# Decoder layer on 8 cores: turned attention removed, score rows packed at 77, GELU and second residual held in PSUM, GpSimd out of the hidden layer, eight warm-up products

## The chip, the cores and the metric

One Trainium2 chip, 8 NeuronCores, no traffic between them. Each core takes 2 of the 16 sequences. The time is device microseconds of the slowest core, input loads and output stores included. Engines are named PE (TensorE), DVE (VectorE), ACT (ScalarE), POOL (GpSimd) and SP (SyncE, which issues all DMAs).

## The reference

All shapes are fixed: x is (16, 256, 256), the context (16, 77, 256), 16 heads of 16.

```python
scores = einsum('bid,bjd->bij', x, x); attn = softmax(scores, axis=1)
x = layernorm(x + einsum('bij,bjd->bid', attn, x))              # stage A
Q, K, V = x @ w_q.T, ctx @ w_k.T, ctx @ w_v.T                   # 16 heads
attn = softmax(where(mask, -1e9, Q K^T / 4))                    # (b, h, 256, 77)
x = layernorm(x + (attn V) @ w_o.T + b_o)                       # stage B
light = feed_forward(x, light_*)                                # 256 -> 128 -> 256
routed_out = feed_forward(x[sel_idx], heavy_*)                  # 256 -> 1024 -> 256
x = layernorm(x + light + scatter(routed_out))                  # stage C
# feed_forward(x) = gelu(rms_norm(x, gamma) @ w1 + b1) @ w2 + b2; all 256 tokens are selected
```

Light and heavy run as one layer with 1152 hidden columns, 9 blocks of 128.

## The kernel before, in words

A core has 4 tiles of 128 tokens, t = 0..3 (two per sequence). Every engine runs one list of calls written out by hand; the lists meet only through semaphores, and beside the ones that a call needs, PE's list has waits of its own between calls, which guard the reuse of the 8 PSUM banks. The tables `TURN_BANKS`, `UP_BANKS` and so on give the bank of each product.

Stage A: `a_score` (PE), `a_row_max` (DVE), `a_exponentials` (ACT), `a_diag` (DVE, adds the residual into the attention matrix), `a_context` (PE), then `statistics`, `moments`, `args` (DVE), `power` (POOL) and `a_norm` (DVE), which gives `x1`. PE begins with `WARM_UP` products of 128x512 bf16 that need no data.

Stage B, per tile: `turn_x1`, `query`, `score` (PE); `mask_scores` and `row_maxima` (DVE, two halves of 8 heads); `shift` (POOL, subtract the row maximum); `exponentials` (ACT) into `probs`, in which each head has `STRIDE` = 80 columns; `turn_probs` (PE, 10 transposes) and `copy_pt` (ACT or DVE) into `pT`; `attend` (PE). The values are laid out along the same columns once (`spread_v`, `mask_v`, giving `vbd`).

- Tiles 0 and 1: ten products against `vbd`, whose extra column is the sum of the exponentials; then `inverse_sums` and `normalise` (DVE), `turn_att` (PE), `high_att` (copy), `project_out` (PE).
- Tiles 2 and 3 (`FIRST_TURNED`): DVE sums the exponentials (`sums`, `invert`), POOL scales the probabilities (`scale`), and `attend_turned` makes the attention output already transposed, in products of 32 columns of `v_packed`, so there is no `turn_att`.

`b_residual` (DVE) adds `res_b` into SBUF; statistics and `rms_norm` read it there and give `xn`; `b_norm` (ACT) gives `x2`. After `turn_xn`, the layer runs in split fp32r numbers: each operand is a high part and a low part, and each product takes three matmuls. For hidden block n (18 in all, 9 per sequence): `up(n)` (6 matmuls), `gelu(n)` (ACT, PSUM into `hid_f`, a ring of 4), `high_hidden(n)` (ACT or DVE), `low_hidden(n)` (13 of 18 on POOL, 5 on DVE), `down(n)` (6 matmuls). `low_w1` and `low_w2` make the weights' low parts. `c_residual`, statistics and `c_norm` end a tile, and SP stores it.

Of the kernel before, what the change touches and what calls it, by code (L numbers as in the profile page):

```python
# [27 lines left out]

STRIDE = 80
# [19 lines left out]
WARM_UP = 6  # L49
# [5 lines left out]

CHUNK_HEADS = [range(c * P // STRIDE, (min((c + 1) * P, HK) - 1) // STRIDE + 1) for c in range(KC)]

WINDOW = [r.start // 2 * 2 for r in CHUNK_HEADS]
SLOTS = 4
SPREAD_CHUNKS = [range(c, min(c + 4, KC)) for c in range(0, KC, 4)]  # L60

CYCLE = STRIDE - DK + P
FILL_CHUNKS = [range(gr * KC // 2 + first, gr * KC // 2 + last) for gr in range(GROUPS) for first, last in ((0, 3), (3, 5))]
# [6 lines left out]
A_CTX_BANKS = (5, 6, 7, 0)  # L70
K_BANKS = (4,)
V_BANKS = (2,)
SPREAD_BANKS = (5, 5, 6)
X1T_BANKS = (1, 3, 7, 4)
Q_BANKS = (4, 6, 7, 4)
SCORE_BANKS = (0, 0, 0, 0)
TURN_BANKS = (5, 7, 4, 5, 7, 4, 5, 0, 4, 5, 0, 2, 7, 4, 5, 3)
PV_BANKS = (6, 1)
ATT_BANKS = (2, 7, 1, 0)
PROJECT_BANKS = (3, 6, 2, 4)  # L80
XN_BANKS = (7, 6, 1, 5)
UP_BANKS = (1, 5, 3, 2, 0, 7, 6, 3, 2, 0, 7, 6, 1, 5, 0, 7, 6, 1)
DOWN_BANKS = (4, 2)
# [16 lines left out]
PACK_HOME = 2  # L100

FIRST_TURNED = 2
# [26 lines left out]
def decoder_layer(nc, x_tok, x_t, ctx_t, w_att, rows, small, mask, slot_rows, w1_first, w1_last, w2, out):  # L129
    with ExitStack() as stack:  # L130
# [12 lines left out]
        var_add = sb("var_add", [P, 2])  # L143
        var_floor = sb("var_floor", [P, 2])
# [25 lines left out]
        res_b = sb("res_b", [P, TILES, D])  # L170
# [20 lines left out]
        exp_total = sb("exp_total", [P, TILES, HEADS])  # L191
        exp_inv = sb("exp_inv", [P, TILES, HEADS])
# [7 lines left out]
        hid_f = sb("hid_f", [P, RING, SEQ])  # L200
# [107 lines left out]
        def _(pool):  # L308
# [24 lines left out]
            g.memset(probs[:, :, :].rearrange("p t (h k) -> p (t h) k", k=STRIDE)[:, :, KEYS:], 0.0).then_inc(padded, 1)  # L333
# [50 lines left out]
            def low_hidden(n):  # L384
                s = n % RING
                pool.wait_ge(*after(hid_high, HID_HIGH_HOMES, n))
                g.tensor_tensor(hid_l[:, s], hid_f[:, s], hid_h[:, s].bitcast(F32), ALU.subtract).then_inc(hid_low[2], 1)  # L387

# [13 lines left out]
            add_bo(0)  # L402
            shift(1, 0)
            shift(1, 1)
            pack_v()
# [3 lines left out]
            shift(3, 1)  # L409
            scale(2, 0)  # L410
            scale(2, 1)
            scale(3, 0)
            scale(3, 1)
            power(B, 0)
            add_bo(2)
            power(B, 1)
            low_w1(1)
            low_w1(2)
            power(B, 2)
            low_w1(3)  # L420
            power(B, 3)
            low_hidden(0)
            low_hidden(1)
            low_w2(0)
            low_hidden(2)
            low_w2(2)
            low_w2(3)
            low_hidden(4)
            low_w2(4)
            low_hidden(5)  # L430
            low_hidden(6)
            low_w2(6)
            join_b2()
# [3 lines left out]
            add_b2(2)  # L437
            add_b2(3)
            low_hidden(7)
            low_hidden(10)  # L440
            low_hidden(11)
            low_hidden(12)
            power(C, 0)
            power(C, 1)
            low_hidden(14)
            low_hidden(15)
            low_hidden(16)
# [4 lines left out]
        def _(act):  # L452
# [48 lines left out]
            def high_att(t):  # L501
                if t >= FIRST_TURNED:
                    act.wait_ge(pv_done, t + 1)
                else:
                    act.wait_ge(att_turned, t + 1)
# [908 lines left out]
```

## Time and profile before

| | |
|---|---|
| runs shown | 79.04 and 364.58 us |
| their median as reported | 221.81 us |
| profiled execution, its own time | 79.02 us |
| its span (core 2, the slowest) | 77.3 us |
| spans of the 8 cores | 75.9 to 77.3 us |
| outside the span | 1.7 us |

With two runs the median is the mean of both. The profiled execution agrees with the run of 79.04 us, and every sum below is made against it: span plus 1.7 us. The run of 364.58 us has nothing in the trace that would belong to it.

### The profile page before, as it was taken

To read this page: it belongs to the slowest core of one execution; us is meant where nothing else is said; L and a number is where in the kernel's file an instruction comes from. 1 tells how busy PE (TensorE), PEld (TensorE's weight loads), DVE (VectorE), ACT (ScalarE), POOL (GpSimd) and SP (SyncE) were. 2 spreads that over 40 slices of the span, in tenths; PEclk is the share of its full clock that TensorE was granted. 3 is DMA by queue.
4 is the path that set the end of the run, shared out by engine and by line. 5 is a ranking of instruction groups with operands and counts; after the bars stand their busy time and mean duration, and the time that the engine had idled before them with its cause. 6 is when DMAs were issued, how large, how long until landed. Compare 5 with 4: busy or idle time off the path is not lost.

```text
span 77.3 us, 1640 instructions; the slowest of 8 cores (75.9 to 77.3 us)
## 1 busy us (share of the span) xinstructions
PE 69.2 (90%) x566; PEld 60.0 (78%) x566; DVE 54.8 (71%) x133; ACT 41.1 (53%) x94; POOL 50.6 (65%) x76
## 2 busy tenths in 40 slices
PE   5879999999999999999998799899999899999500
PEld 2167888879989889977765589799999799999400
DVE  0002687997999999999989998944803789652950
ACT  5102475029897999994493489825620344632000
POOL 6700001550399999799989769999999765574140
PEclk9999999999999999999999999999999999999998
DMA  0879999997300000000000000000000000030012
GB/s 5 250 201 252 280 294 307 324 345 272 119 0 0 0 4 8 0 0 0 0 4 0 0 8 0 0 0 0 8 0 0 0 0 0 0 136 0 0 51 85
DMA packets 3431, 5.71 MB, mean 74 GB/s; under 512 B 736, under 2 KB 1376, under 8 KB 3424
## 3 DMA queue, kind: packets, MB, share of 16 engines
q1 hardware_dynamic: 3424, 5.62, 23.5%
q8 instruction: 4, 0.07, 0.4%
q14 instruction: 3, 0.02, 0.1%
HBM read 5.09 MB, written 0.52 MB: 73 GB/s over the span
## 4 chain that ended last, share of the span: by engine, by line
PE 51%; POOL 18%; ACT 10%; DVE 6%; issue 5%; DMA 5%; POOLq 1%; DVEq 0%; ACTq 0%
PE psum L1167 11%; PE psum L1000 7%; POOL hid_l L387 7%; PE psum L1061 5%; PE psum L1011 5%; DMA xT<-x_t 5%; POOL w_l L391 4%; PE psum L1135 4%; POOL resid L376 4%; PE psum L1158 4%; ACT pT L498 3%; PE psum L1087 3%; PE psum L1041 3%; ACT probs L490 3%; PE psum L1028 2%
## 5 line engine op out<-in xcount | busy, mean ns | idle before, releaser
L342 POOL TENSOR_TENSOR rstd<-var_in,neg_half 128x1 f32<-128x1 f32 (+1 forms) x12 | 7.6, 630 | 17.2 <-DVE var_in L698 15.6
L550 ACT ACTIVATE hid_f<-psum,small_c 128x256 f32<-128x256 f32 x18 | 8.2, 471 | 6.1 <-PE psum L1158 3.7
L387 POOL TENSOR_TENSOR hid_l<-hid_f,hid_h 128x256 fp32r<-128x256 f32 x13 | 10.1, 786 | 1.9 <-DVE hid_h L843 1.6
L1167 PE MATMUL psum<-w_h,hid_h 128*128 128x256 f32 x36 | 10.4, 290 | 0.6 <-POOL w_l L391 0.4
L1158 PE MATMUL psum<-xn_h,w_h 128*128 128x256 f32 x36 | 10.3, 287 | 0.0
L1167 PE MATMUL psum<-w_l,hid_h 128*128 128x256 f32 x36 | 10.2, 282 | 0.0
L1167 PE MATMUL psum<-w_h,hid_l 128*128 128x256 f32 x36 | 10.2, 282 | 0.0
L1158 PE MATMUL psum<-xn_h,w_l 128*128 128x256 f32 x36 | 10.1, 281 | 0.0
L353 POOL TENSOR_TENSOR probs<-probs,row_max 128x616 f32<-128x616 f32 x8 | 9.6, 1226 | 0.7 <-DVE row_max L750 0.6
L1158 PE MATMUL psum<-xn_l,w_h 128*128 128x256 f32 x36 | 10.1, 281 | 0.0
L843 DVE CAST hid_h<-hid_f 128x256 fp32r<-128x256 f32 x10 | 5.9, 585 | 5.0 <-PE psum L1167 4.9
L381 POOL TENSOR_TENSOR w_l<-w_f,w_h 128x640 fp32r<-128x640 f32 (+1 forms) x4 | 5.7, 1425 | 3.3 <-ACT w_h L528 3.3
L1167 PEld LDWEIGHTS psum<-w_h,hid_h 128*128 128x128 f32 x36 | 6.8, 189 | 1.1 <-issue 0.6
L498 ACT ACTIVATE pT<-psum 128x384 f32<-128x384 f32 (+1 forms) x15 | 6.2, 450 | 2.1 <-PE psum L1087 2.1
L1158 PEld LDWEIGHTS psum<-xn_h,w_h 128*128 128x128 f32 x36 | 6.8, 189 | 0.4 <-issue 0.3
L1158 PEld LDWEIGHTS psum<-xn_l,w_h 128*128 128x128 f32 x36 | 6.8, 189 | 0.0
L1158 PEld LDWEIGHTS psum<-xn_h,w_l 128*128 128x128 f32 x36 | 6.8, 189 | 0.0
L1167 PEld LDWEIGHTS psum<-w_l,hid_h 128*128 128x128 f32 x36 | 6.8, 188 | 0.0
L1167 PEld LDWEIGHTS psum<-w_h,hid_l 128*128 128x128 f32 x36 | 6.8, 188 | 0.0
L563 ACT ACTIVATE hid_h<-hid_f 128x256 fp32r<-128x256 f32 x8 | 3.2, 416 | 6.2 <-PE psum L1167 6.1
L1000 PE MATMUL psum<-xT 128*128 128x256 f32 x16 | 5.7, 530 | 0.8 <-DMA xT<-x_t 0.8
L1000 PEld LDWEIGHTS psum<-xT 128*128 128x128 f32 x16 | 4.3, 278 | 2.7 <-DMA xT<-x_t 1.7
(103 smaller groups left out, 173.7 us busy)
## 6 DMA issues: line engine op xcount, KB each, us to landing
w_f<-w SPq DMA_DIRECT2D x3, 384.0 KB, 9.8
wT<-w_att SPq DMA_DIRECT2D x4, 256.0 KB, 6.7
w_f<-w_first SPq DMA_DIRECT2D x1, 640.0 KB, 7.8
xT<-x_t SPq DMA_DIRECT2D x2, 256.0 KB, 4.4
xs<-x_tok SPq DMA_DIRECT2D x2, 256.0 KB, 5.0
w_f<-w_last SPq DMA_DIRECT2D x1, 512.0 KB, 8.6
out<-resid SPq DMA_DIRECT2D x4, 128.0 KB, 1.9
rows_b<-rows SPq DMA_DIRECT2D x1, 384.0 KB, 10.6
```

The costliest lines, as they stand in the source:

```text
L342: g.tensor_tensor(rstd[:, stage, t, 0:n], var_in[:, stage, t, 0:n], neg_half[:, 0:n], ALU.pow).then_inc(rstd_ready[stage], 1)
L353: g.tensor_tensor(part, part, row_max[:, t, gr * GH:(gr + 1) * GH].unsqueeze(2).to_broadcast([P, GH, KEYS]), ALU.subtract).then_inc(shifte ...
L381: g.tensor_tensor(w1_l[:, d, cols], w1_f[:, d, cols], w1_h[:, d, cols].bitcast(F32), ALU.subtract).then_inc(w1_low, 1)
L387: g.tensor_tensor(hid_l[:, s], hid_f[:, s], hid_h[:, s].bitcast(F32), ALU.subtract).then_inc(hid_low[2], 1)
L498: s_.activation(pT[:, t % 2, chunks.start:chunks.stop], bank(TURN_BANKS[n], len(chunks), P), ACT.Copy).then_inc(pt_copied[0], 1)
L550: s_.activation(hid_f[:, n % RING], psum[:, UP_BANKS[n], 0:SEQ], ACT.Gelu, bias=small_c[:, f:f + 1]).then_inc(gelu_done, 1)
L843: v.tensor_copy(hid_h[:, s], hid_f[:, s]).then_inc(hid_high[1], 1)
L1000: e = t_.matmul(psum[:, A_SCORE_BANKS[t], 0:SEQ], xT[:, b, d, rows], xT[:, b, d], start=(d == 0), stop=(d == DT - 1))
L1011: e = t_.matmul(psum[:, A_CTX_BANKS[t], 0:D], attn[:, b, j, i * P:(i + 1) * P], x_scaled[:, b, j], start=(j == 0), stop=(j == TOK - 1))
L1061: e = t_.matmul(bank(Q_BANKS[t], GROUPS, P)[:, gr], wT[:, 0, d, gr * P:(gr + 1) * P], x1T[:, t % 2, d], start=(d == 0), stop=(d == DT - 1))
L1158: e = t_.matmul(psum[:, UP_BANKS[n], 0:SEQ], w[:, d, cols], xp[:, b, d], start=(d == 0 and w is w1_h and xp is xn_h), stop=(d == DT - 1 an ...
L1167: e = t_.matmul(down_out(TOK * b + j), h[:, s, j * P:(j + 1) * P], w[:, f], start=(f == 0 and (b > 0 or j == 0) and h is hid_h and w is w2_h),
```

## The change

- `FIRST_TURNED`, `sums`, `invert`, `scale`, `pack_v` and `attend_turned` go; all four tiles go through `attend`, `inverse_sums`, `normalise`, `turn_att`.
- `STRIDE` is 77: the heads lie without padding. `vbd` has 3 slots per chunk instead of 4 and is spread in two parts of 5 chunks; the ten transposes of a tile come in three fills (4, 4, 2) instead of four (3, 2, 3, 2).
- `gelu` writes back to its own PSUM bank; `high_hidden` and `low_hidden` read it there, and `hid_f` goes. All 18 `low_hidden` are on DVE; POOL has none.
- The second residual is added in place in the projection's bank; statistics, `rms_norm` and `b_norm` read it there. The pair of variances is made by two instructions. `add_bo` is on POOL only.
- `WARM_UP` is 8. The order and the banks of all lists are new.

```diff
-STRIDE = 80
+STRIDE = KEYS
...
-WARM_UP = 6
+WARM_UP = 8
...
-SPREAD_CHUNKS = [range(c, min(c + 4, KC)) for c in range(0, KC, 4)]
+SPREAD_CHUNKS = [range(0, KC // 2), range(KC // 2, KC)]
...
-FILL_CHUNKS = [range(gr * KC // 2 + first, gr * KC // 2 + last) for gr in range(GROUPS) for first, last in ((0, 3), (3, 5))]
+FILL_CHUNKS = [range(c, min(c + BANK // P, KC)) for c in range(0, KC, BANK // P)]
...
-FIRST_TURNED = 2
...
+        def hidden(n):
+            return psum[:, UP_BANKS[n], 0:SEQ]
+
+        def projection(t):
+            return psum[:, PROJECT_BANKS[t], 0:D]
...
             def b_norm(t):
 
                 act.wait_ge(rstd_ready[B], t + 1)
-                act.wait_ge(added[B], t + 1)
-                s_.activation(x2[:, t], res_b[:, t], ACT.Copy, scale=rstd[:, B, t, 0:1]).then_inc(x2_ready, 1)
+
+                act.wait_ge(xn_ready, t + 1)
+                s_.activation(x2[:, t], projection(t), ACT.Copy, scale=rstd[:, B, t, 0:1]).then_inc(x2_ready, 1)
...
             def gelu(n):
                 act.wait_ge(up_done, n + 1)
-                if n >= RING:
-                    act.wait_ge(*after(hid_low, HID_LOW_HOMES, n - RING))
                 f = n % FC
-                s_.activation(hid_f[:, n % RING], psum[:, UP_BANKS[n], 0:SEQ], ACT.Gelu,
-                              bias=small_c[:, f:f + 1]).then_inc(gelu_done, 1)
+
+                s_.activation(hidden(n), hidden(n), ACT.Gelu, bias=small_c[:, f:f + 1]).then_inc(gelu_done, 1)
...
-                s_.activation(hid_h[:, s], hid_f[:, s], ACT.Copy).then_inc(hid_high[0], 1)
+                s_.activation(hid_h[:, s], hidden(n), ACT.Copy).then_inc(hid_high[0], 1)
...
+            def floor_variance(t):
+
+                dve.wait_ge(moments_done[B], t + 1)
+                v.tensor_scalar(var_in[:, B, t, 1:2], mean_var[:, B, t, 1:2], VAR_FLOOR, None, ALU.max
+                                ).then_inc(var_ready[B], 1)
...
-                v.tensor_tensor(res_b[:, t], psum[:, PROJECT_BANKS[t], 0:D], res_b[:, t], ALU.add).then_inc(added[B], 1)
+                v.tensor_tensor(projection(t), projection(t), x1_bo[:, t], ALU.add).then_inc(added[B], 1)
...
             def rms_norm(t):
-                apply_norm(B, t, xn, res_b[:, t], 1, xn_ready)
+                apply_norm(B, t, xn, projection(t), 1, xn_ready)
...
             def low_hidden(n):
                 s = n % RING
                 dve.wait_ge(*after(hid_high, HID_HIGH_HOMES, n))
-                v.tensor_tensor(hid_l[:, s], hid_f[:, s], hid_h[:, s].bitcast(F32), ALU.subtract).then_inc(hid_low[1], 1)
+                if n >= RING:
+                    b, f = divmod(n - RING, FC)
+                    if f == FC - 1:
+                        dve.wait_ge(ffn_done, TOK * (b + 1))
+                    else:
+                        dve.wait_ge(down_done, b * (FC - 1) + f + 1)
+                v.tensor_tensor(hid_l[:, s], hidden(n), hid_h[:, s].bitcast(F32), ALU.subtract).then_inc(hid_low, 1)
...
             def attend(t, k):
-                if t >= FIRST_TURNED:
-                    attend_turned(t, k)
-                    return
                 pe.wait_ge(*after(pt_copied, PT_HOMES, FILLS * t + k))
...
             a_score(3)
-            project_k()
             a_context(0)
             a_context(1)
+            project_k()
             a_context(2)
```

PE around the attention of tiles 2 and 3, before. L1087 are the transposes of the probabilities, L1117 the turned products, L1135 `project_out`, L1142 `turn_xn`.

```order
L1135 MATMUL psum<-wT,attT 128x256 x2
L1087 MATMUL psum<-ident,probs 128x128 x5
L1117 MATMUL psum<-pT,v_packed 32x128 x8
L1087 MATMUL psum<-ident,probs 128x128 x5
L1117 MATMUL psum<-pT,v_packed 32x128 x8
L1087 MATMUL psum<-ident,probs 128x128 x5
L1117 MATMUL psum<-pT,v_packed 32x128 x8
L1135 MATMUL psum<-wT,attT 128x256 x2
L1117 MATMUL psum<-pT,v_packed 32x128 x8
L1142 MATMUL psum<-ident,xn 128x128 x4
L1135 MATMUL psum<-wT,attT 128x256 x2
```

PE at the same place, now. L1039 are the transposes, L1050 `attend`, L1059 `turn_att`, L1067 `project_out`, L1074 `turn_xn`.

```order
L1039 MATMUL psum<-ident,probs 128x128 x4
L1059 MATMUL psum<-ident,att 128x128 x2
L1039 MATMUL psum<-ident,probs 128x128 x2
L1074 MATMUL psum<-ident,xn 128x128 x4
L1067 MATMUL psum<-wT,attT 128x256 x2
L1050 MATMUL psum<-vbd,pT 128x51
L1050 MATMUL psum<-vbd,pT 128x34
L1050 MATMUL psum<-vbd,pT 128x51 x2
L1050 MATMUL psum<-vbd,pT 128x34 x2
```

The 32 turned products (8 per half tile) are 20 products against `vbd` now, with two more pairs of transposes; `turn_xn` for sequence 0 stands ahead of the last two fills of tile 3, and the projection of tile 3 stands after the first two `down`.

POOL from the end of stage B into the hidden layer, before. L342 is `power`, L381 `low_w1`, L387 `low_hidden`, L391 `low_w2`, L371 and L376 the rows of b2.

```order
L342 TENSOR_TENSOR rstd<-var_in,neg_half 128x2
L387 TENSOR_TENSOR hid_l<-hid_f,hid_h 128x256 x2
L391 TENSOR_TENSOR w_l<-w_f,w_h 128x256
L387 TENSOR_TENSOR hid_l<-hid_f,hid_h 128x256
L391 TENSOR_TENSOR w_l<-w_f,w_h 128x256 x2
L387 TENSOR_TENSOR hid_l<-hid_f,hid_h 128x256
L391 TENSOR_TENSOR w_l<-w_f,w_h 128x256
L387 TENSOR_TENSOR hid_l<-hid_f,hid_h 128x256 x2
```

POOL at that place now. L327 is `power`, L359 `low_w2`, L354 `low_w1`, L349 `add_b2`.

```order
L327 TENSOR_TENSOR rstd<-var_in,neg_half 128x2
L359 TENSOR_TENSOR w_l<-w_f,w_h 128x256
L354 TENSOR_TENSOR w_l<-w_f,w_h 128x512
L327 TENSOR_TENSOR rstd<-var_in,neg_half 128x2
L359 TENSOR_TENSOR w_l<-w_f,w_h 128x256 x6
L327 TENSOR_TENSOR rstd<-var_in,neg_half 128x2
L359 TENSOR_TENSOR w_l<-w_f,w_h 128x256
L349 TENSOR_TENSOR resid<-x,b_b 128x256 x3
L327 TENSOR_TENSOR rstd<-var_in,neg_half 128x2
```

No hidden block is on POOL any more, and the last `low_w1` stands between the powers of tiles 0 and 1.

## Rows read from the trace of the kernel before

**Rows 1.** Spans and granted clock of cores

```profile
core 2: 77.3 us, clock 0.996
core 7: 75.9 us, clock 1.000
```

**Rows 2.** Busy time per engine in two stretches of core 2

```profile
core 2: us, PE busy (x) PEld busy (x) DVE busy (x) ACT busy (x) POOL busy (x), PEclk, DMA share, GB/s
17.00:43.00 26.00, 25.09 (x281) 21.33 (x280) 25.07 (x50) 21.36 (x47) 21.65 (x21) 1.00 0.10 35
44.70:72.60 27.90, 27.22 (x221) 26.49 (x220) 17.98 (x42) 13.06 (x31) 21.80 (x29) 1.00 0.03 11
```

**Rows 3.** PE in order of time, core 2: start us, us, then engine, line, operation

```profile
0.85 2.72 PE L1193 MATMUL psum<-const-bfloat16-1.0 128*128 128x512 bf16 x6 [0.85 <-PEq L1407]
4.40 5.67 PE L1000 MATMUL psum<-xT 128*128 128x256 f32 x16 [0.83 <-DMA xT<-x_t]
9.91 1.21 PE L1019 MATMUL psum<-ctxT,wT 128*128 128x154 f32 x8
11.17 3.69 PE L1011 MATMUL psum<-x_scaled,attn 128*128 128x256 f32 x16
14.92 1.89 PE L1028 MATMUL psum<-wT,ctxT 128*77 128x256 f32 x8
```

**Rows 4.** The same for core 0

```profile
3.52 2.74 PE L1000 MATMUL psum<-xT 128*128 128x256 f32 x8
7.08 1.99 PE L1000 MATMUL psum<-xT 128*128 128x256 f32 x8 [0.82 <-DMA xT<-x_t]
9.36 1.05 PE L1019 MATMUL psum<-ctxT,wT 128*128 128x154 f32 x6 [0.28 <-DMA wT<-w_att]
```

**Rows 5.** PE in stage B, core 2, in order of time

```profile
29.80 1.20 PE L1101 MATMUL psum<-vbd,pT 128*128 128x34 f32 x10
30.84 0.42 PE L1087 MATMUL psum<-ident,probs 128*128 128x128 f32 x2
...
32.89 0.42 PE L1127 MATMUL psum<-ident,att 128*128 128x128 f32 x2
33.15 0.53 PE L1101 MATMUL psum<-vbd,pT 128*128 128x51 f32 x4
...
37.40 0.65 PE L1117 MATMUL psum<-pT,v_packed 128*32 128x128 f32 x16
37.98 0.77 PE L1087 MATMUL psum<-ident,probs 128*128 128x128 f32 x5
38.67 0.64 PE L1117 MATMUL psum<-pT,v_packed 128*32 128x128 f32 x16
```

**Rows 6.** PE rows that follow an idle time in brackets, core 2

```profile
43.01 0.63 PE L1142 MATMUL psum<-ident,xn 128*128 128x128 f32 x4 [0.79 <-DVE xn L703]
...
50.27 0.36 PE L1167 MATMUL psum<-w_h,hid_h 128*128 128x256 f32 x1 [0.38 <-POOL w_l L391]
...
61.50 0.39 PE L1167 MATMUL psum<-w_h,hid_h 128*128 128x256 f32 x1 [0.26 <-POOL hid_l L387]
```

**Rows 7.** DVE, then POOL, in order of time at 41 us

```profile
41.24 1.62 DVE L703 TENSOR_SCALAR xn<-res_b,mean_var,rstd 128x256 f32<-128x256 f32 x1
...
41.18 2.82 POOL L381 TENSOR_TENSOR w_l<-w_f,w_h 128x640 fp32r<-128x640 f32 x2
```

**Rows 8.** Instruction groups: busy us, mean ns of one, idle before

```profile
L754 DVE TENSOR_REDUCE exp_total<-probs 128x8 f32<-128x616 f32 x4 | 3.1, 763 | 0.0
L843 DVE CAST hid_h<-hid_f 128x256 fp32r<-128x256 f32 x10 | 5.9, 585 | 5.0 <-PE psum L1167 4.9
L796 DVE TENSOR_TENSOR xn_l<-psum,xn_h 128x256 fp32r<-128x256 f32 x4 | 1.5, 420 | 1.0 <-ACT xn_h L543 1.0
L490 ACT ACTIVATE probs<-probs 128x616 f32<-128x616 f32 x8 | 5.8, 742 | 0.0
L387 POOL TENSOR_TENSOR hid_l<-hid_f,hid_h 128x256 fp32r<-128x256 f32 x13 | 10.1, 786 | 1.9 <-DVE hid_h L843 1.6
```

More of the change, by code:

```diff
@@ L401, in _ @@
             shift(0, 1)
-            add_bo(0)
+            low_w1(1)
+            low_w2(0)
+            join_b2()
             shift(1, 0)
             shift(1, 1)
-            pack_v()
+            low_w1(2)
             shift(2, 0)
@@ L408, in _ @@
             shift(3, 0)
[L409 to L413, printed above, removed]
+            add_bo(0)
+            add_bo(1)
+            add_bo(2)
+            add_bo(3)
             power(B, 0)
-            add_bo(2)
+            low_w2(1)
+            low_w1(3)
             power(B, 1)
[L417 to L425, printed above, removed]
             low_w2(2)
             low_w2(3)
-            low_hidden(4)
             low_w2(4)
-            low_hidden(5)
-            low_hidden(6)
+            low_w2(5)
             low_w2(6)
-            join_b2()
+            low_w2(7)
+            power(B, 2)
             low_w2(8)
@@ L613, in _ @@
             copy_pt(2, 2)
-            copy_pt(2, 3)
+            high_att(1)
             copy_pt(3, 0)
-            copy_pt(3, 1)
+            exponentials(3, 1)
+            high_w1(3)
+            b_norm(0)
             high_att(2)
-            copy_pt(3, 2)
-            b_norm(0)
             b_norm(1)
@@ L683, in statistics @@
                 dve.wait_ge(a_ctx if stage == A else added[stage], t + 1)
-                row = psum[:, A_CTX_BANKS[t], 0:D] if stage == A else (res_b if stage == B else resid)[:, t]
+                row = psum[:, A_CTX_BANKS[t], 0:D] if stage == A else projection(t) if stage == B else resid[:, t]
                 v.bn_stats(stats[:, stage, t], row).then_inc(stats_done[stage], 1)
@@ L930, in _ @@
             moments(B, 1)
+            floor_variance(1)
             args(B, 1)
             rms_norm(0)
-            copy_pt(3, 3)
-            add_bo(3)
+            inverse_sums(2)
+            normalise(2)
             rms_norm(1)
-            b_residual(2)
-            high_att(3)
-            statistics(B, 2)
+            copy_pt(3, 1)
             low_xn(0, 0)
             low_xn(0, 1)
+            b_residual(2)
+            statistics(B, 2)
             moments(B, 2)
+            floor_variance(2)
             args(B, 2)
+            inverse_sums(3)
+            normalise(3)
+            rms_norm(2)
+            low_hidden(0)
+            low_hidden(1)
+            high_hidden(2)
+            low_hidden(2)
+            low_hidden(3)
+            high_att(3)
+            high_hidden(4)
+            low_hidden(4)
+            high_hidden(5)
+            low_hidden(5)
             b_residual(3)
@@ new lines, in _ @@
+            pe.wait_ge(x1_ready, 2)
+            pe.wait_ge(x1_ready, 3)
+            pe.wait_ge(kbd_ready, 2)
+            score(0)
+            pe.wait_ge(x1t_copied[0], 1)
+            turn_x1(1)
+            pe.wait_ge(q_high[0], 1)
+            turn_x1(2)
+            pe.wait_ge(x1_ready, 4)
+            turn_x1(3)
+            pe.wait_ge(v_copied, 1)
+            spread_v(0)
+            pe.wait_ge(x1t_copied[0], 2)
+            query(1)
+            pe.wait_ge(masked, 2)
+            query(2)
@@ L1314, in _ @@
+            up(7)
+            pe.wait_ge(hid_low, 2)
+            up(8)
+            pe.wait_ge(x2_ready, 3)
+            turn_att(3)
+            pe.wait_ge(hid_low, 3)
             down(0)
             down(1)
+            pe.wait_ge(hid_low, 4)
+            project_out(3)
             down(2)
-            pe.wait_ge(gelu_done, 1)
-            turn_xn(1, 0)
-            pe.wait_ge(gelu_done, 2)
-            turn_xn(1, 1)
-            pe.wait_ge(gelu_done, 3)
-            up(7)
-            pe.wait_ge(gelu_done, 4)
```

507 lines of the change are left out of this document (205 added, 302 removed).

## The prediction

> **What bounds the kernel now.** I read the spans of the cores first. Core 2 is the slowest, 77.3 us, core 7 the fastest, 75.9 [rows 1]; the profiled execution took 79.02 us, so 1.7 us lie outside the span. Then the busy time of two stretches [rows 2]: from 17 to 43 us PE is busy 25.09 of 26.0 and DVE 25.07 of 26.0; in the hidden layer, 44.7 to 72.6, PE is busy 27.22 of 27.9 and every other engine has at least 6 us free. So PE sets the end of the hidden layer, and in stage B two engines are full. PE in order of time tells which of the two leads: its rows stand back to back, and where it did wait the row says so in brackets. There are three such rows behind 17 us [rows 6]: `turn_xn` at 43.01 waited for `rms_norm`, a `down` at 50.27 for a low part of w2 on POOL, and a `down` at 61.50 for a hidden low part on POOL. I take PE's list as the path and ask of each edit what it adds to that list, and which wait in it goes or comes.
>
> **Start.** PE's six warm-up products start at 0.85 and the first scores at 4.40, after an idle time for the data [rows 3]. On core 2 the 16 rows of the scores take 5.67 us; on core 0 the last eight take 1.99 us, 0.25 each [rows 4]. The granted clock column reads 1.00 throughout, but the pace is that of the two levels: a warm-up product of 512 columns every 0.43 us is 1.2 GHz, and a score row at 0.25 with its start is 2.4 GHz. Core 0, whose scores started at 3.52, with no bracket behind the warm-up, had the fast pace for the second sequence; core 2, whose PE stood 0.83 us, worked most of its sixteen at the slow one. Eight products end near 4.4 instead of 3.6, so this gap closes on every core. The gain ends where data does: core 0's second sequence landed at 7.08 only. Scores then end at 7.1 + 2.0 = 9.1 where core 2's end at 10.07. Second, `project_k`, which waited 0.28 us for its weights on core 0 [rows 4], stands behind two `a_context` now, whose inputs are made in the meantime. From 9.1 PE has the four contexts (3.5 us net of overlap), `project_k` (1.05) and a pair of transposes (0.2): 13.85 against 14.92 on core 2 [rows 3]. Gain **1.1 us**. Bounds: nothing, if the pace rises no sooner, and 1.3 if the second sequence lands sooner than on core 0.
>
> The Trainium skill (TensorE: Matmul & The Clock Gate, Part 1) says that the clock is throttled by default and activity releases it; this trace agrees, the core without a gap is the one that turned fast first. The same section warns that the moment differs from run to run and that one should not fit to a count of slow products. By that the start would gain anything from nothing to the bound above, which is why the lower bound is nothing.
>
> **Attention of tiles 2 and 3.** Five chunks against `vbd` take 30.84 - 29.80 = 1.04 us, so a tile 2.08; `turn_att` takes 33.15 - 32.89 = 0.26 [rows 5]. A turned half tile takes 37.98 - 37.40 = 0.58, so a tile 1.16 [rows 5]. PE gains 2.08 + 0.26 - 1.16 = 1.18 us of work per tile, **2.4 us** for two. These rows are paced by their weight loads (34 columns cost as much as 51), so STRIDE 77, which only makes some products 51 columns wide, and the narrower spread cost nothing; the ten transposes stay ten. The lower bound is 1.9, if three fills instead of four save an entry each; the upper 2.8. What leaves elsewhere is larger but off PE: on DVE four sums at 0.76 [rows 8] and their reciprocals, on POOL four `scale`; what enters DVE is two `inverse_sums`, two `normalise` and one `shift`. DVE falls below PE in this stretch.
>
> **Second residual in PSUM.** `rms_norm` of tile 1 took 1.62 us while POOL ran two `low_w1` from 41.18 [rows 7], and PE waited behind it. A DVE row with one PSUM input and the same 256 columns takes 0.42 (the `xn_l` rows) [rows 8]. The operand now comes from PSUM, and the two `low_w1` stand elsewhere in POOL's list. From the last row before it, the start at 43.01 is late by 0.79 in brackets [rows 6]; gain **0.8**. The Trainium skill (SBUF — State Buffer, Who interferes with whom) says that a DVE instruction with at most one SBUF input outside the two-port modes does not contend with GpSimd; this row agrees from the other side. The page VectorE: DVE Perf Modes (Rules for kernel authors) speaks against it: copy matmul output to SBUF first if many operations follow. By that rule the three readers would each be slower, but the copies of 256 columns from PSUM and the contended casts from SBUF (0.585 mean [rows 8]) put the order the other way here.
>
> **Hidden layer.** Thirteen `low_hidden` leave POOL (0.786 each) and enter DVE at the `xn_l` price, 0.42 [rows 8]: 5.5 us more on DVE, which has 27.9 - 18.0 = 9.9 us free there, and three `low_w2` leave it. POOL has only `low_w2`, which now starts before stage B ends. Both POOL waits of PE go: the starts at 50.27 and 61.50 were late by 0.5 and 0.4 us against a row every 0.12, of which the brackets show 0.38 and 0.26 [rows 6]. Gain **0.9**. In-place GELU takes no ring slot, so nine `up` can run in a row; its output is held in PSUM until `low_hidden`, and `up(7)` waits for `low_hidden(0)`: PE needs 7 x 0.7 = 4.9 us to get there, and DVE has only the tile-2 norm ahead of it, about 3 us. Covered; without that cover PE would stand for the difference. `project_out(3)` moves behind `down(1)`: the same work, 0 net, and `turn_xn` of sequence 1 comes four `down` later (2.9 us) than the projection, in which DVE makes eight or nine rows of 0.42, 3.6 us. With the third `down` before it, at 0.7, this is covered by nothing to spare; I charge 0.2.
>
> **New waits in stage B.** POOL's `power` for tile 1 stands behind `low_w1(3)`. That needs `high_w1(3)` on ACT, after `exponentials(3, 1)`, after `shift(3, 1)`, which DVE has behind the first residual. From the end of `project_out(0)` this chain is: `shift` 0.76 and `exponentials` 0.74 [rows 8], `low_w1` 2.82 / 2 = 1.41 [rows 7], and ten short rows of 0.2 to 0.5, together 6.5 to 7. PE has in that time 16 chunks (3.3), 20 transposes at (38.67 - 37.98) / 5 = 0.14 [rows 5] (2.8), two `turn_att` (0.5) and `project_out(1)` (1.1): 7.7. So it arrives 0.7 to 1.2 us early, and costs nothing.
>
> **The sum.** 77.3 - 1.1 + 2.4 - 0.8 - 0.9 + 0.2 = 77.1 in round numbers; with 1.7 outside it **78.8 us**. Against 79.0 this is no change: about 2% is what a measurement of this kernel can tell.
>
> **The rivals.**
> - *PE keeps its list* (0.55): 78.8. Its own range is 77.6 to 80.2: the start may give nothing (+1.1), or the added products only 1.9 and the small delays of PE's rows too short for brackets go as well (-1.2).
> - *DVE, not PE, sets the pace of stage B* (0.22). Both were full [rows 2]. If PE's rows there are stretched by short waits for DVE, the added products fit into them and the 2.4 us are not seen: 78.8 - 2.4 = 76.4. For it: DVE's list loses 4.5 us and gains about 2.5. Against: the rows of PE are paced like weight loads even where nothing could have been waited for.
> - *The chain into the hidden layer is late* (0.23). It is the one above, from `b_residual(0)` over `shift(3, 1)` and `low_w1(3)` to `power` and `rms_norm(1)`. PE has nothing else in its list ahead of `turn_xn`, so each microsecond beyond the 0.7 to 1.2 of slack moves the end by one. If two of its steps take the prices of rows 7 (1.62 instead of 0.42 for the DVE row, and 1.41 more if POOL is in another low part when called), it is 2.6 longer and 1.4 to 1.9 late: 80.2 to 80.7; **80.6**, slower than before. It decides from 1.2 us of added delay.
> - That the change does not what it says: if the clock is no earlier, this costs the 1.1 of the start, inside the first case.
>
> **Numbers.** Predicted is the likeliest, 78.8. The range must reach to both rivals until 2 in 10 are left out: 76.7 to 80.8. Faster than 77.4 are the second case and a little of the first: 0.25. Slower than 80.6 is about half of the third case and a tail: 0.17. Between: 0.58.
>
> **What would show it.** In the profile after: scores of the second sequence at 0.25 per row on the slowest core, and its contexts starting at about 9 us; five chunks of tiles 2 and 3 at 1.04; `turn_xn` with no bracket; the first `up` at 44.0 to 44.5 (it was 44.7 at the head of the second stretch), though `project_out(3)` is not among what precedes it; no bracket that names POOL behind it. I am wrong if the first `up` comes before 43 (second case) or if `turn_xn` waits on DVE or POOL by more than a microsecond (third), or if DVE cannot keep up with the blocks, which would show as brackets naming `hid_l` ahead of `down`.

## The result and the profile after

The kernel after the change takes **77.36 us** (median of 11 runs, 77.15 to 77.88); the kernel before takes 78.91 (10 runs). The ratio is **0.987 [0.983, 0.991]**: 1.5 us faster, a small gain that lies inside the 2% called no change. The profiled execution took 77.20 us. In some executions all or some of the cores have a granted clock of 0.80 to 0.84 and spans of 82 us and more; every ratio leaves these out, and where a profiled execution is of that kind (`a_res_sbuf`, `b_unturned`, `b_all`) only its other cores are read.

The slowest core after is core 4 with a span of 75.2 us, the fastest core 7 with 74.4 (they were 77.3 and 75.9 [rows 1]).

The two stretches of core 4 that answer to [rows 2]; same columns:

```profile
17.00:43.00 26.00, 26.00 (x255) 24.18 (x256) 23.11 (x49) 20.54 (x39) 24.06 (x26) 1.00 0.11 34
43.10:70.40 27.30, 27.30 (x228) 27.09 (x227) 18.11 (x54) 13.03 (x33) 6.58 (x10) 1.00 0.03 11
```

PE is busy in all of both; it was 25.09 of 26.0 and 27.22 of 27.9. DVE fell from 25.07 to 23.11 in the first, and POOL from 21.80 to 6.58 in the second, while DVE there did not rise (17.98, 18.11).

PE in order of time on core 4, for [rows 3 to 5]. L955 `a_score`, L966 `a_context`, L974 `project_k`, L1016 `query`, L1050 `attend`, L1039 `turn_probs`, L1059 `turn_att`, L1067 `project_out`, L1074 `turn_xn`, L1090 `up`:

```profile
0.85 3.57 PE L1125 MATMUL psum<-const-bfloat16-1.0 128*128 128x512 bf16 x8 [0.85 <-PEq L1334]
4.21 5.21 PE L955 MATMUL psum<-xT 128*128 128x256 f32 x16
9.30 2.00 PE L966 MATMUL psum<-x_scaled,attn 128*128 128x256 f32 x8
...
14.19 1.05 PE L1016 MATMUL psum<-x1T,wT 128*128 128x128 f32 x8
...
37.16 2.33 PE L1050 MATMUL psum<-vbd,pT 128*128 128x51 f32 x20
39.33 0.62 PE L1039 MATMUL psum<-ident,probs 128*128 128x128 f32 x4
39.95 0.41 PE L1059 MATMUL psum<-ident,att 128*128 128x128 f32 x2
40.19 0.38 PE L1039 MATMUL psum<-ident,probs 128*128 128x128 f32 x2
40.41 0.61 PE L1074 MATMUL psum<-ident,xn 128*128 128x128 f32 x4
40.92 1.10 PE L1067 MATMUL psum<-wT,attT 128*128 128x256 f32 x4
41.86 1.42 PE L1050 MATMUL psum<-vbd,pT 128*128 128x51 f32 x12
43.12 0.36 PE L1090 MATMUL psum<-xn_h,w_h 128*128 128x256 f32 x1
```

The gap between warm-up and scores is gone, `turn_xn` has no bracket, and twenty products against `vbd` take 39.33 - 37.16 = 2.17 us. (A row names the shape of its first product; half of these have 51 columns and half 34.) The view of waits for PE, core 4 (line and releaser: us in total, times, longest), is a single line:

```profile
PE psum L1125 <- PEq L1334: 0.8, 1, 0.8
```

Nothing of the three waits of [rows 6] is left, nor of the one for the data [rows 3]; behind the first context no PE row of any of the eight cores has a bracket. The fourth `project_out` now stands between two `down`:

```profile
51.19 1.03 PE L1067 MATMUL psum<-wT,attT 128*128 128x256 f32 x4
51.87 0.47 PE L1099 MATMUL psum<-w_h,hid_h 128*128 128x256 f32 x1
```

The page of after puts the chain that ended last on PE nearly whole:

```profile
PE 82%; DMA 8%; DVE 2%; issue 1%; SPq 1%; POOLq 1%; POOL 1%
```

DVE and POOL around `rms_norm`, after, core 4 (L650 `rms_norm`, L716 `normalise`; L359 `low_w2`, L354 `low_w1`, L327 `power`), for [rows 7]:

```profile
38.64 0.54 DVE L650 TENSOR_SCALAR xn<-psum,mean_var,rstd 128x256 f32<-128x256 f32 x1
...
39.38 0.42 DVE L716 TENSOR_TENSOR att<-psum,row_inv 128x256 f32<-128x256 f32 x1
39.72 0.53 DVE L650 TENSOR_SCALAR xn<-psum,mean_var,rstd 128x256 f32<-128x256 f32 x1
```

```profile
37.58 1.26 POOL L354 TENSOR_TENSOR w_l<-w_f,w_h 128x512 fp32r<-128x512 f32 x1
38.80 0.70 POOL L327 TENSOR_TENSOR rstd<-var_in,neg_half 128x2 f32<-128x2 f32 x1
39.47 4.16 POOL L359 TENSOR_TENSOR w_l<-w_f,w_h 128x256 fp32r<-128x256 f32 x6
```

`rms_norm` takes 0.54 instead of 1.62 although POOL works beside it. The second one ends at 39.72 + 0.53 = 40.25, and `turn_xn` starts at 40.41: the chain is in time by 0.16 us.

Where the time went, as PE's starts: each row's time is from its start to the next row's start, added up per operation, core 2 before and core 4 after.

| PE | before | after | difference | forecast |
|---|---|---|---|---|
| start, scores, contexts, `project_k`, a pair of transposes | 14.92 | 14.19 | -0.73 | -1.1 |
| `attend`, turned products, `turn_att`, without the wait | 7.49 | 9.47 | +1.98 | +2.4 |
| wait for `rms_norm` | 0.86 | 0 | -0.86 | -0.8 |
| `up` and `down` | 27.31 | 26.05 | -1.26 | -0.9 + 0.2 |
| `turn_probs` 5.24, `project_out` 4.05, `spread_v` 2.52, `turn_xn` 1.01, `query` 3.68 | 16.50 | 15.14 | -1.36 | 0 |
| `project_v`, rest of `turn_x1` | 2.38 | 2.53 | +0.15 | 0 |
| end of PE | 72.40 | 70.34 | -2.06 | -0.2 |

`score` is 2.94 in both and makes the columns whole to 0.02 us; from PE's end to the end of the span it is 4.9 us in both. The +1.98 of the second row has two parts. For tiles 2 and 3 the products and `turn_att` take 4.64 where the turned products took 2.31: +2.33. For tiles 0 and 1, which went the same way before, they take 4.84 instead of 5.19: -0.35.

### The profile page after: what moved, and what is told of

Its sections match the earlier page's. It is cut to its first block, busy times and chain, and to the rows that moved or that the text cites. A ratio compares the mean times of both kernels' runs of the same rounds, so it can differ in the third digit from the quotient of the medians.

```text
span 75.2 us, 1577 instructions; the slowest of 8 cores (74.4 to 75.2 us)
## 1 busy us (share of the span) xinstructions
PE 69.5 (92%) x548; PEld 62.7 (83%) x548; DVE 51.8 (69%) x141; ACT 41.4 (55%) x90; POOL 37.0 (49%) x58
## 4 chain that ended last, share of the span: by engine, by line
PE 82%; DMA 8%; DVE 2%; issue 1%; SPq 1%; POOLq 1%; POOL 1%
PE psum L1090 17%; PE psum L1099 16%; PE psum L1050 12%; DMA xT<-x_t 8%; PE psum L1039 6%; PE psum L1067 5%; PE psum L966 5%; PE psum L1016 5%; PE psum L1027 4%; PE psum L996 3%; PE psum L955 3%; PE psum L983 2%; PE psum L1059 2%; PE psum L974 1%; PE psum L1007 1%
## 5 line engine op out<-in xcount | busy, mean ns | idle before, releaser
L327 POOL TENSOR_TENSOR rstd<-var_in,neg_half 128x1 f32<-128x1 f32 (+1 forms) x12 | 8.1, 675 | 30.8 <-DVE var_in L639 24.1
L501 ACT ACTIVATE psum<-psum,small_c 128x256 f32<-128x256 f32 x18 | 8.1, 448 | 5.2 <-PE psum L1090 5.1
L1090 PE MATMUL psum<-xn_h,w_h 128*128 128x256 f32 x36 | 10.2, 283 | 0.0
L1090 PE MATMUL psum<-xn_l,w_h 128*128 128x256 f32 x36 | 10.1, 280 | 0.0
L1090 PE MATMUL psum<-xn_h,w_l 128*128 128x256 f32 x36 | 10.1, 280 | 0.0
L1050 PEld LDWEIGHTS psum<-vbd,pT 128*128 128x128 f32 x80 | 9.6, 192 | 0.3 <-ACT pT L452 0.2
L1050 PE MATMUL psum<-vbd,pT 128*128 128x34 f32 (+1 forms) x80 | 9.6, 272 | 0.0
L751 DVE TENSOR_TENSOR hid_l<-psum,hid_h 128x256 fp32r<-128x256 f32 x18 | 7.4, 422 | 2.3 <-ACT hid_h L513 1.8
L338 POOL TENSOR_TENSOR probs<-probs,row_max 128x616 f32<-128x616 f32 x7 | 8.4, 1225 | 0.5 <-DVE row_max L697 0.5
L513 ACT ACTIVATE hid_h<-psum 128x256 fp32r<-128x256 f32 x10 | 3.8, 383 | 6.0 <-PE psum L1099 6.0
L1090 PEld LDWEIGHTS psum<-xn_l,w_h 128*128 128x128 f32 x36 | 6.8, 188 | 0.0
L1090 PEld LDWEIGHTS psum<-xn_h,w_h 128*128 128x128 f32 x36 | 6.8, 188 | 0.0
L1090 PEld LDWEIGHTS psum<-xn_h,w_l 128*128 128x128 f32 x36 | 6.8, 188 | 0.0
L354 POOL TENSOR_TENSOR w_l<-w_f,w_h 128x640 fp32r<-128x640 f32 (+1 forms) x4 | 5.7, 1413 | 1.8 <-ACT w_h L479 1.7
L691 DVE TENSOR_TENSOR probs<-psum,limit 128x616 f32<-128x616 f32 x8 | 6.1, 794 | 0.5 <-PE psum L1027 0.4
L359 POOL TENSOR_TENSOR w_l<-w_f,w_h 128x256 fp32r<-128x256 f32 x9 | 6.3, 725 | 0.0
```

The costliest lines, as they stand in the source:

```text
L338: g.tensor_tensor(part, part, row_max[:, t, gr * GH:(gr + 1) * GH].unsqueeze(2).to_broadcast([P, GH, KEYS]), ALU.subtract).then_inc(shifte ...
L354: g.tensor_tensor(w1_l[:, d, cols], w1_f[:, d, cols], w1_h[:, d, cols].bitcast(F32), ALU.subtract).then_inc(w1_low, 1)
L359: g.tensor_tensor(w2_l[:, f], w2_f[:, f], w2_h[:, f].bitcast(F32), ALU.subtract).then_inc(w2_low[2], 1)
L501: s_.activation(hidden(n), hidden(n), ACT.Gelu, bias=small_c[:, f:f + 1]).then_inc(gelu_done, 1)
L513: s_.activation(hid_h[:, s], hidden(n), ACT.Copy).then_inc(hid_high[0], 1)
L691: v.tensor_tensor(of_blocks(t, gr), scores_of(t, gr).rearrange("p a (h k) -> p a h k", k=KEYS), limit[:, t].unsqueeze(1).unsqueeze(1).to_b ...
```

## The experiments

The first four kernels share one set of runs of before (median 78.93). In these short diffs line numbers and the tables of banks are left out.

**Warm-up alone, both ways.** The changed kernel with six products:

```diff
-WARM_UP = 8
+WARM_UP = 6
```

> The changed kernel with six warm-up products instead of eight, nothing else. If the gap ahead of the first scores costs the fast pace (my account of the start), cores whose data lands late run most of the score rows at 0.43 us and the slowest core loses 0.5 to 1.0 us against the changed kernel's 77.3: 77.8 to 78.3, and the spans of the cores spread by over 1 us again. If the start gained only by the contexts standing ahead of the key projection, the time stays within 0.2 us of 77.3 and the spread within 0.8 us.

Measured 77.94 us (77.63 to 78.55), ratio to before 0.989 [0.983, 0.995]. PE on its slowest core, 3:

```profile
0.85 2.72 PE L1125 MATMUL psum<-const-bfloat16-1.0 128*128 128x512 bf16 x6 [0.85 <-PEq L1334]
4.07 6.46 PE L955 MATMUL psum<-xT 128*128 128x256 f32 x16 [0.50 <-DMA xT<-x_t]
10.36 1.89 PE L966 MATMUL psum<-x_scaled,attn 128*128 128x256 f32 x8
```

The gap for the data is back and the sixteen scores take 0.40 each, most of them at the slow pace of one every 0.43, so the contexts start at 10.36; its span is 76.2, those of the other seven 74.5 to 75.2. The two products are worth about 0.6 us through the core that is late: the slowest core has 75.6 to 76.6 in the six executions here and 75.1 to 75.8 in those of the changed kernel.

And before with eight:

```diff
-WARM_UP = 6
+WARM_UP = 8
```

> The kernel before with eight warm-up products, nothing else. By my account of the start the slowest core gains 0.4 to 0.9 us of the 78.9 and the score rows turn fast before 7 us on every core; what is left of the start's gain belongs to the order of the contexts. If the warm-up is not what matters, 78.9 stays within 0.2.

Measured 78.45 (78.19 to 79.07), ratio 0.994 [0.990, 0.998]. The first transposes of x1 stand at 13.3 to 14.0 on all cores, where they stood at 13.3 to 14.7: on the slowest core 0.69 of the start's 0.73 is there without the new order of the contexts. Two cores lost it again. PE on core 4, and then on core 5, at the same place in the list (L1135 `project_out`):

```profile
32.73 2.00 PE L1135 MATMUL psum<-wT,attT 128*128 128x256 f32 x4
```

```profile
32.68 1.13 PE L1135 MATMUL psum<-wT,attT 128*128 128x256 f32 x4
```

The windows 33 to 36 us of these two cores (columns of [rows 2]):

```profile
33.00:36.00 3.00, 3.00 (x11) 2.54 (x11) 2.08 (x7) 1.06 (x3) 2.25 (x3) 0.50 0.00 0
```

```profile
33.00:36.00 3.00, 3.00 (x19) 2.29 (x18) 2.93 (x10) 1.61 (x4) 3.00 (x3) 1.00 0.00 0
```

Core 4 had a granted clock of 0.50 there, though PE stood busy, and its first `up` comes at 44.46 against 43.60 on core 5: 0.86 us.

**The hidden layer alone, in the old kernel.** With the lines below go the lists of POOL, ACT and DVE for the hidden blocks, and PE's waits that guard the banks.

```diff
-HID_LOW_HOMES = (2, 2, 2, 1, 2, 2, 2, 2, 1, 1, 2, 2, 2, 1, 2, 2, 2, 1)
+HID_LOW_HOMES = (1,) * 18
-W2_LOW_HOMES = (2, 1, 2, 2, 2, 1, 2, 1, 2)
+W2_LOW_HOMES = (2,) * 9
...
-                s_.activation(hid_f[:, n % RING], psum[:, UP_BANKS[n], 0:SEQ], ACT.Gelu,
+                s_.activation(hidden(n), hidden(n), ACT.Gelu,
```

> The kernel before with only the hidden layer of the changed one: GELU in place in PSUM, all 18 low parts on DVE, none on GpSimd, w2's low parts all on GpSimd. If the two waits for GpSimd in the hidden layer are the whole gain there, as I forecast, it is 0.9 us: 78.0. If the short delays without brackets go too, up to 1.4: 77.5. If stage B and not the hidden layer set the end (DVE as the pace), the time stays at 78.9.

Measured 78.27 (77.53 to 78.74), ratio 0.988 [0.981, 0.996]. On its core 0 `up` takes 13.09 and `down` 12.95, together 26.04, the sum of the changed kernel to 0.01 and 1.27 less than before. All of PE's waits there:

```profile
PE psum L1001 <- DMA xT<-x_t: 1.5, 2, 1.3
PE psum L1194 <- PEq L1408: 0.8, 1, 0.8
PE psum L1143 <- DVE xn L690: 0.8, 1, 0.8
PE psum L1020 <- DMA wT<-w_att: 0.3, 1, 0.3
```

The two POOL waits are gone, the wait for `xn` stays. This part carries its -1.26 alone. The time shows only 0.7 of it: with six warm-up products one core is late at the start, here core 4, whose contexts begin at 11.68 and whose span is 76.7, against 74.8 to 75.4 on the others.

**GELU back into SBUF, in the changed kernel.** GpSimd stays out.

```diff
-                s_.activation(hidden(n), hidden(n), ACT.Gelu, bias=small_c[:, f:f + 1]).then_inc(gelu_done, 1)
+                if n >= RING:
+                    act.wait_ge(hid_low, n - RING + 1)
+                s_.activation(hid_f[:, n % RING], hidden(n), ACT.Gelu, bias=small_c[:, f:f + 1]).then_inc(gelu_done, 1)
```

> The changed kernel with the GELU written to a ring of four buffers in SBUF again; the low parts stay on DVE and off GpSimd. If GpSimd's part in the hidden layer was what cost, the place of the GELU's output costs nothing: 77.3 within 0.2. If the ring was the cost, ScalarE waits for low parts from the fifth block on and the nine consecutive up products outrun it: PE waits 0.5 to 1 us ahead of the first down products, 77.8 to 78.3.

Measured 77.35 (77.05 to 77.58), ratio 0.981 [0.975, 0.986]: nothing lost. The groups of `gelu` and `low_hidden` on core 4, then those of the changed kernel (columns of [rows 8]):

```profile
L504 ACT ACTIVATE hid_f<-psum,small_c 128x256 f32<-128x256 f32 x18 | 8.5, 471 | 6.6 <-PE psum L1093 4.4 <-DVE hid_l L754 2.1
L754 DVE TENSOR_TENSOR hid_l<-hid_f,hid_h 128x256 fp32r<-128x256 f32 x18 | 8.3, 480 | 1.7 <-ACT hid_h L516 1.5
```

```profile
L501 ACT ACTIVATE psum<-psum,small_c 128x256 f32<-128x256 f32 x18 | 8.1, 448 | 5.2 <-PE psum L1090 5.1
L751 DVE TENSOR_TENSOR hid_l<-psum,hid_h 128x256 fp32r<-128x256 f32 x18 | 7.4, 422 | 2.3 <-ACT hid_h L513 1.8
```

ACT does wait 2.1 us for ring slots and both rows are longer, and PE's `up` and `down` are the same to 0.1 us. The groups of `high_hidden` on DVE, in the same order:

```profile
L793 DVE CAST hid_h<-hid_f 128x256 fp32r<-128x256 f32 x8 | 2.8, 357 | 2.3 <-PE psum L1102 2.3
```

```profile
L790 DVE CAST hid_h<-psum 128x256 fp32r<-128x256 f32 x8 | 3.3, 418 | 2.1 <-PE psum L1099 2.1
```

The cast from SBUF, 0.585 beside POOL's `low_hidden` [rows 8], takes 0.357 without it, less than the 0.418 from PSUM. What counted in the hidden layer is that GpSimd's `low_hidden` left it, not where GELU writes. Also, this kernel is the changed one but for GELU, and in the same set of runs `a_warm6`, with two warm-up products fewer, is 0.6 us above it, though the two intervals overlap.

**The second residual back in SBUF, in the changed kernel.** The statistics and `b_norm` read it there too.

```diff
-                v.tensor_tensor(projection(t), projection(t), x1_bo[:, t], ALU.add).then_inc(added[B], 1)
+                v.tensor_tensor(x1_bo[:, t], projection(t), x1_bo[:, t], ALU.add).then_inc(added[B], 1)
...
-                apply_norm(B, t, xn, projection(t), 1, xn_ready)
+                apply_norm(B, t, xn, x1_bo[:, t], 1, xn_ready)
```

> The changed kernel with the second residual written to SBUF again and read there by the statistics, the norm and ScalarE. If the place of the residual is what freed the norm from GpSimd, the norm rows meet GpSimd's low parts and some take over 1 us; PE's slack of 0.7 to 1.2 us ahead of the transposes covers one such row, so 77.3 to 78.1. If the order of GpSimd's list was what freed it, no row is longer than 0.6 and the time stays at 77.3.

This run gave no time to compare. The spans of the six cores that can be read are 74.5 to 75.4, as after (74.4 to 75.2). Two answers for core 1, the rows of `xn` and PE's waits:

```profile
L650 DVE TENSOR_SCALAR xn<-x_bo,mean_var,rstd x4: 405/610/816, 37.6 to 54.0; 128x256 f32<-128x256 f32 x4
```

```profile
PE psum L1125 <- PEq L1334: 0.8, 1, 0.8
PE psum L955 <- DMA xT<-x_t: 0.3, 1, 0.3
```

Minimum, median and maximum of `xn` are 0.41, 0.61 and 0.82 us: some are longer than from PSUM, none is 1.62, and PE waits for none. With POOL's new order, keeping the residual in PSUM is worth 0.1 to 0.2 us at most; the order alone takes the wait away. Whether the PSUM operand alone, with POOL's old order, would have done so too was not tried; 0.54 in every row beside a busy POOL speaks for it.

**Only that wait, in the old kernel.** POOL does not begin the next `low_w1` until `rms_norm(1)` is done.

```diff
             power(B, 1)
+            pool.wait_ge(xn_ready, 2)
             low_w1(1)
```

> The kernel before with one wait added on GpSimd: its second low part of w1 starts only when the norm of tile 1 is done. If that norm took 1.62 us because GpSimd held what it reads through, the norm row falls to about 0.42 and TensorE's idle of 0.79 us before the transposes goes: 78.9 - 0.8 = 78.1, unless the later low parts of w1 are then missed in the hidden layer, which gives it back: 78.9.

Measured 78.72 (fastest 77.59), ratio 0.993 [0.989, 0.997]. On core 1, the rows of `xn`, then all of PE's waits:

```profile
L704 DVE TENSOR_SCALAR xn<-res_b,mean_var,rstd x4: 400/412/819, 38.7 to 45.8; 128x256 f32<-128x256 f32 x4
```

```profile
PE psum L1001 <- DMA xT<-x_t: 1.1, 2, 0.7
PE psum L1194 <- PEq L1408: 0.8, 1, 0.8
PE psum L1168 <- POOL w_l L391: 0.6, 1, 0.6
PE psum L1168 <- POOL hid_l L387: 0.3, 1, 0.3
```

Same instruction, same SBUF operand, no GpSimd beside it: 0.41 instead of 1.62, and the 64 turned products, from start to next start, take 2.30 instead of 3.17, so the 0.86 is real. But `up` takes 13.9 instead of 13.6: POOL is later by what it waited, and PE pays half of it back at the low parts of w2. The Trainium skill (SBUF — State Buffer, Who interferes with whom) says that DVE in a two-port mode and GpSimd exclude each other for the length of a whole instruction; 1.62 against 0.41 agrees.

**Tiles 2 and 3 untransposed, in the old kernel**, and nothing else. `b_unturned` gave four spans that can be read, 79.0 to 80.8, and one time, 81.69 against 79.02. The same kernel ran again as `b_unturned2`.

```diff
-FIRST_TURNED = 2
+FIRST_TURNED = 9
...
-            sums(2, 0)
-            invert(2, 0)
...
+            inverse_sums(2)
+            normalise(2)
...
             attend(2, 0)
+            attend(2, 1)
...
+            turn_att(2)
             attend(3, 0)
```

> The kernel before with all four tiles through the untransposed attention (stride 80 kept): per tile 20 product rows against vbd and two transposes in place of 32 short rows; sums, reciprocals and scaling of the probabilities go. If PE's list is the path, the time rises by the added work, 2.0 to 2.4 us less what leaves DVE and GpSimd frees in waits (0.8 at the hidden layer's first transposes): 80.1 to 81.3. If DVE or GpSimd set the pace of that stage, it falls or stays: 77.5 to 78.9.

> The kernel of b_unturned again, whose first run had cores of both dies at a lower clock. On its four undisturbed cores the span was 79.0 to 80.8 against 75.9 to 77.3 before. If TensorE's list is the path: 80.9 to 81.9 us; if DVE sets the pace: 78.9 or less.

Measured 82.33 (81.59 at best) against 79.14, ratio **1.040 [1.033, 1.048]**: 3.2 us slower, 0.4 above the range expected. PE's new waits on core 2:

```profile
...
PE psum L1118 <- DVE att L764: 0.7, 2, 0.3
PE psum L1126 <- DVE attT L826: 0.6, 1, 0.6
```

From the first transposes to the first `up` are 46.35 - 13.87 = 32.48 us; before has 44.73 - 14.70 = 30.03. Of the 2.45 more, 1.27 are the new waits for `normalise` and `high_att`, and 0.86 were won at `xn`, so 2.0 is work, net of what neighbours gave back (`project_out` takes 3.80 here, 4.05 before). It is near the changed kernel's +1.98. The rest of the 3.2 us lies on the slowest core: on core 0, whose granted clock fell once in stage B, the same stretch takes 33.87. DVE has four sums less here, and the time went up, not down: DVE did not set the pace.

**Everything but the attention, in the old kernel.** Warm-up, hidden layer and POOL's wait, and in `b_all` also the contexts of tiles 0 and 1 ahead of `project_k`.

```diff
-WARM_UP = 6
+WARM_UP = 8
-HID_LOW_HOMES = (2, 2, 2, 1, 2, 2, 2, 2, 1, 1, 2, 2, 2, 1, 2, 2, 2, 1)
+HID_LOW_HOMES = (1,) * 18
...
             power(B, 1)
+            pool.wait_ge(xn_ready, 2)
```

> The kernel before with its turned attention and stride 80, plus the hidden layer in PSUM and off GpSimd, eight warm-up products, two contexts ahead of the key projection, and GpSimd held from its second low part of w1 until the norm of tile 1 is done. If PE's list is the path, it keeps every gain of the change and does not pay the 2.0 us of the untransposed attention: 77.3 - 2.0 + up to 0.9 of small waits that stay = 75.3 to 76.4. If DVE sets the pace of stage B, which it still loads with sums, it stays at 77 to 78.

No execution gave a time to compare, and the expectation was missed: the spans of the two cores that can be read are 77.2 and 78.1, which is not faster than before. PE on core 1, span 77.2:

```profile
10.23 1.97 PE L1013 MATMUL psum<-x_scaled,attn 128*128 128x256 f32 x8 [0.88 <-DVE attn L662]
...
14.66 1.99 PE L1013 MATMUL psum<-x_scaled,attn 128*128 128x256 f32 x8 [1.41 <-ACT x_scaled L502]
```

The third context stood 1.41 us: on ACT the scaling of its input is queued behind the copy that needs `project_k`, which is later now. Moving one product on PE alone, without ACT's list, cost more than the start can give.

> The same combination as b_all but with the start's order of the kernel before (key projection ahead of the contexts, whose move had left ScalarE's last scale waiting behind it): turned attention, hidden layer in PSUM and off GpSimd, eight warm-up products, GpSimd held until the norm of tile 1. From b_all's undisturbed core the stretch from the first transposes to the end takes 60.7 us, and b_warm8 reaches these transposes at 13.5: a span of 74.2 on most cores, 75.1 where the clock of TensorE falls once in stage B as on two cores of b_warm8. Time 75.9 to 76.8, below the changed kernel's 77.3. If instead DVE sets the pace of stage B, it is no faster than the changed kernel: 77.3 or more.

Measured **76.71 us** (76.16 at best), ratio **0.968 [0.963, 0.974]**, the fastest kernel of this study. Its spans are 74.2 to 74.7; all of PE's waits on the slowest core, 3:

```profile
PE psum L1195 <- PEq L1409: 0.8, 1, 0.8
PE psum L1002 <- DMA xT<-x_t: 0.3, 1, 0.3
```

No `w_l` and no `hid_l` among them: with GpSimd out of the hidden layer its wait at `xn` is free. `up` and `down` take 26.01, the turned products 2.30, and PE ends at 69.54, 0.80 before the changed kernel's 70.34. The five operations that took 16.50 before and 15.14 after take 16.52 here: none of their gain comes with the warm-up, the hidden layer or POOL's wait.

## Why the prediction was right, and where it was wrong

The forecast of no change held, 1.4 us above what was measured, and it held by the width of its range: the largest single change was not in the sum, and 77.36 lies just below 77.4, where the forecast had put 0.25, mostly for the second rival. The kernel moved by -1.5 us where -0.2 was forecast, and by -2.06 at PE's end. Outside the span are 77.20 - 75.2 = 2.0 us now, where the sum took the 1.7 of before. The first case's upper end, 80.2, is 0.3 more than 78.8 and the 1.1 named for it.

- **PE's list is the path.** Right: PE 26.00 of 26.00, and `b_unturned2` put work on it and took work off DVE, which cost 3.2 us. The forecast's own mark for the second rival, a first `up` before 43, was met by seven of eight cores (42.2 to 43.0, core 4 at 43.12), and yet the mechanism is not that one. A mark shared by two causes could not tell them apart; the forecast 44.0 to 44.5 was a miss.
- **Small delays without brackets, forecast at 0.** This is the step that failed: the term of the unbracketed work was mis-sized, -1.36 measured, and -1.7 with the attention of tiles 0 and 1. I had the transposes "stay ten" and the spread "cost nothing", and named the small delays only in the low end of the first case's range, -1.2 with a cheaper attention. Which operation follows which goes with differences of about 0.1 us each time. Core 2 before:

```profile
40.52 1.13 PE L1135 MATMUL psum<-wT,attT 128*128 128x256 f32 x4
41.58 0.65 PE L1117 MATMUL psum<-pT,v_packed 128*32 128x128 f32 x16
...
43.67 1.10 PE L1135 MATMUL psum<-wT,attT 128*128 128x256 f32 x4
44.73 0.35 PE L1158 MATMUL psum<-xn_h,w_h 128*128 128x256 f32 x1
```

`project_out` took 1.06 ahead of turned products and of `up`, and takes 0.93 now; the last, standing between two `down`, 0.68 (51.87 - 51.19). With `project_out` -0.58, `turn_probs` -0.31, `spread_v` -0.25, `turn_xn` -0.14 and `query` -0.08, this is the largest part of the difference to the forecast. `b_all2` has none of it, and `b_unturned2`, with the old spread and fills, has 3.80 for `project_out` but still 2.52 for `spread_v`. So the gain belongs to the new attention: part of `project_out` to the untransposed tiles, `spread_v` to stride, spread or order. Which of stride, fills, order and banks gives the rest was not tried, and the cause of these delays stays open.
- **Hidden layer.** Right in cause, -1.26 instead of -0.7 net. `b_hid_psum` shows the same sum to 0.01 us. I priced two late starts and charged 0.2 for `project_out(3)`, behind which no wait came; the rest are delays shorter than a bracket. DVE's load was wrong: 5.5 us more for `low_hidden`, less three `low_w2`, came out as 0.1 (17.98, 18.11), since the casts to `hid_h` fell from 10 of 0.585 to 8 of 0.418. "Contended casts from SBUF" was a reason against POOL in the hidden layer, not against SBUF (`a_hid_sbuf`).
- **Attention.** For tiles 2 and 3, which is what I priced, +2.33 against +2.4, so right: a tile 2.09 and 2.17 where I had 2.08. The whole is +1.98, because tiles 0 and 1 got cheaper by 0.35, which I had at nothing; it belongs to the step that failed. That 51 columns cost nearly what 34 do was right.
- **Start.** -0.73 instead of -1.1. Core 4 reached the fast pace late: its sixteen scores took 5.09, the contexts began at 9.30 and not at 9.1. That the core without a gap turned fast first holds for cores 0 and 2 only. Core 7 before stood 0.45 us for its data, and its first eight scores took 2.29, core 0's 2.74:

```profile
4.02 2.29 PE L1000 MATMUL psum<-xT 128*128 128x256 f32 x8 [0.45 <-DMA xT<-x_t]
```

So the gap alone does not say when the pace rises; what the traces show is that in either kernel no core with eight products reaches its contexts as late as the latest with six (9.30 against 10.36 in the changed one, 10.55 against 11.17 in the old one). `b_warm8` shows that the gain is the warm-up's, not the contexts' order, and `b_all` that the order needs ACT's with it.
- **Residual.** Size right, -0.86 against -0.8, and of the two reasons given one is shown: POOL's order alone ends the wait (`b_wait`, `a_res_sbuf`), and with it the place of the operand gives 0.1 to 0.2. The place alone was not tried.
- **Third rival.** The chain over `low_w1(3)` and `power` came 0.16 us early, where I had reckoned 0.7 to 1.2. It was late on no core of the profiled execution, but it was near.

So the change carries a cost of 2.3 us, the untransposed tiles, and pays it back nearly twice with the rest. `b_all2`, which has neither this cost nor the 1.7 of small delays, is 0.65 us faster than the changed kernel, 76.71 against 77.36 in two sets of runs, and 0.80 at PE's end. The turned products within the changed kernel's order were not tried.

## What to carry to other kernels

When one engine's rows stand back to back, add up starts to next starts per operation, not only the brackets: here changes too short for a bracket made over 1 us. Take a bundle apart before judging it, since one part can cost what the others bring: the best kernel here is the old one with two parts of the bundle, warm-up and hidden layer, and one wait on POOL. And when a contended instruction is on the path, first move the other engine's work away from it, then see that the work moved has slack where it lands.

## What the runs showed of the hardware that was not expected

The granted clock can fall in the middle of dense work. In `b_warm8` two cores went to 0.50 at 32.8 us for 3.4 us with PE busy 3.00 of 3.00, at 0.86 us of cost; core 0 of `b_unturned2` did the same at 32.8, core 0 of `b_all` at 35.2 and core 1 of `b_unturned` at 47.0. No core of the changed kernel did in its profiled execution. The clock column also reads 1.00 at the start, where a warm-up product of 512 columns every 0.42 us (4.21 - 0.85 = 3.36 for eight) shows 1.2 GHz: there the rows tell the level, not the column.

A DVE row of 256 columns from PSUM took 0.422 us where the same row with both inputs in SBUF took 0.480 on average, and `xn` from PSUM had 0.54 in each of four rows, from SBUF 0.40 to 0.82: the PSUM operand is not the fastest but the steadiest beside a busy GpSimd.
